# The one-hot of a group's places made ahead of the group's gathers, in the one-pass attention layer of a four-layer graph network

## The diff under test

GpSimd's loop over the groups issues the same instructions with the same waits. The wait for the places, the wait for the expansion two groups back and the one-hot now stand ahead of the wait for the ring and the group's four gathers.

```diff
         @block.gpsimd
         def _(pool):
             for g in range(groups):
+                pool.wait_ge(s_place[g % 2], (g // 2 + 1) * 16)
+                if g >= 2:
+
+                    pool.wait_ge(s_expanded, 2 * (g - 1))
+                nc.gpsimd.tensor_scalar(hotT[:, g % 2, :, :], place[:, g % 2, :].rearrange("p (q n) -> p q n", n=P),
+                                        k.part[:, 0:1], None, ALU.is_equal).then_inc(s_hotT, 1)
                 if g >= 2 * PER:
 
                     pool.wait_ge(s_used, 2 * (g - 2 * PER + 1))
...
                     pool.indirect_dma_start(got[:, slot(g) + q, 0:2 * D], None, k.kv_table,
                                             bass.IndirectOffsetOnAxis(ap=k.pair_step[:, s:s + 1], axis=0))\
                         .then_inc(s_got[g % (2 * PER)], 16)
-                pool.wait_ge(s_place[g % 2], (g // 2 + 1) * 16)
-                if g >= 2:
-
-                    pool.wait_ge(s_expanded, 2 * (g - 1))
-                nc.gpsimd.tensor_scalar(hotT[:, g % 2, :, :], place[:, g % 2, :].rearrange("p (q n) -> p q n", n=P),
-                                        k.part[:, 0:1], None, ALU.is_equal).then_inc(s_hotT, 1)
```

## The program it belongs to

```python
key_e = k_r[etype, src]
val_e = v_r[etype, src]
att = (q[dst] * key_e).sum(-1) * rel_pri[etype] / sqrt_dk
seg = dst * r + etype
m = jax.ops.segment_max(att, seg, num_segments=s)
ex = jnp.exp(att - m[seg])
den = jax.ops.segment_sum(ex, seg, num_segments=s)
alpha = ex / den[seg]
hmsg = jax.ops.segment_sum(alpha[..., None] * val_e, seg, num_segments=s)
```

## Baseline

| | |
|---|---|
| median of 3 runs | 8937.27 us (8931.68 to 8975.78) |
| profiled execution | 8929.03 us, span 8927.2 us |
| granted TensorE clock, mean of the span | 0.855 |
| TensorE, VectorE, GpSimd, ScalarE busy | 74%, 57%, 59%, 39% of the span |
| the changed one-hot (L977) | 208 instructions, 334.2 us busy, 1607 ns each |
| the layer's gathers (L970) | 832 instructions, 813.7 us busy, 978 ns each |

### Profiler output for the unedited kernel

How to read it: one execution, slowest core, us unless ns; L and a number is a source line. 1 busy time by engine, 2 the same in 40 slices (tenths; PEclk the granted TensorE clock), 3 DMA queues, 4 the chain that set the end, 5 groups by cost and what they waited for, 6 DMA issues and landing times. The chain is left out here.

```text
span 8927.2 us, 118301 instructions
## 1 busy us (share of the span) xinstructions
PE 6565.5 (74%) x26625; PEld 4174.1 (47%) x26625; DVE 5114.0 (57%) x11362; ACT 3478.5 (39%) x8516; POOL 5250.7 (59%) x5176
## 2 busy tenths in 40 slices
PE   1799976888888876477776677774788888855554
PEld 0355543444444445355554555553666663433333
DVE  6322227888888865566666666667555554133334
ACT  0111112333333321355554555552566663333333
POOL 0677746666666610277774577771577770177775
PEclk6899988999999988777777777777899999977777
DMA  0333325555555521455553555553444443333332
GB/s 13 99 121 121 126 106 180 154 148 153 153 152 151 153 79 41 113 151 149 155 151 105 164 150 150 154 152 95 121 130 130 130 121 128 139 104 104 104 104 76
DMA packets 619006, 1123.79 MB, mean 126 GB/s; under 512 B 248839, under 2 KB 365008, under 8 KB 606048
## 3 DMA queue, kind: packets, MB, share of 16 engines
q0 software_dynamic: 251328, 663.04, 26.2%
q1 hardware_dynamic: 353151, 446.27, 15.9%
q10 hardware_dynamic: 14112, 9.64, 0.4%
HBM read 922.45 MB, written 196.02 MB: 125 GB/s over the span
## 5 line engine op out<-in xcount | busy, mean ns | idle before, releaser
L1910 POOL DMA_INDIRECT ga_got<-h_table,src_at x1664 | 1706.2, 1025 | 1188.8 <-POOLq L1785 536.2
L1333 POOL DMA_INDIRECT ag_got<-kr_table,pair_step x832 | 792.6, 953 | 656.6 <-SPq L1310 403.3
L2047 PE MATMUL ga_ps_sum<-ga_got,ga_hot 128*128 128x264 f32 x3328 | 1134.9, 491 | 59.1 <-DVE ga_got L2122 30.8
L970 POOL DMA_INDIRECT hp_got<-kv_table,pair_step x832 | 813.7, 978 | 518.7 <-PE hp_ps_u L1111 209.4
L2659 POOL DMA_INDIRECT ml_got<-p_table,ml_at x832 | 792.9, 953 | 479.0 <-issue 251.5
L1365 PE MATMUL ag_sum<-ag_got,ag_hot 128*128 128x256 f32 x1664 | 597.2, 522 | 461.6 <-DMA ag_got<-kr_table,pair_step 459.4
L483 POOL DMA_INDIRECT sorted_rows<-step_w x782 | 749.4, 958 | 238.8 <-issue 238.8
L2047 PEld LDWEIGHTS ga_ps_sum<-ga_got,ga_hot 128*128 128x128 f32 x3328 | 734.0, 239 | 279.6 <-issue 88.1
L2141 DVE TENSOR_TENSOR acc<-acc,ga_ps_sum 128x264 f32 x1664 | 706.0, 424 | 263.3 <-PE ga_ps_sum L2047 145.0
L1401 DVE TENSOR_TENSOR acc<-acc,ag_sum 128x256 f32 x832 | 350.7, 422 | 690.2 <-PE ag_sum L1365 646.0
L1365 PEld LDWEIGHTS ag_sum<-ag_got,ag_hot 128*128 128x128 f32 x1664 | 411.4, 259 | 647.6 <-issue 401.7
(11 more groups left out here) (444 smaller groups left out, 12034.4 us busy)
## 6 DMA issues: line engine op xcount, KB each, us to landing
ga_place<-place_ext SPq DMA_DIRECT2D x416, 256.0 KB, 4.1
kv_table<-acc SPq DMA_DIRECT2D x49, 2048.0 KB, 7.3
hp_place<-place_ext SPq DMA_DIRECT2D x208, 256.0 KB, 3.5
kr_table<-rp_p_out SPq DMA_DIRECT2D x49, 1024.0 KB, 3.8
ga_got<-h_table,src_at POOLq DMA_INDIRECT x1664, 2.8
ml_attr<-in_edge_attr SPq DMA_DIRECT2D x832, 32.0 KB
hp_got<-kv_table,pair_step POOLq DMA_INDIRECT x832, 3.7
ml_got<-p_table,ml_at POOLq DMA_INDIRECT x832
```

The source lines that it names most:

```text
L970: pool.indirect_dma_start(got[:, slot(g) + q, 0:2 * D], None, k.kv_table, bass.IndirectOffsetOnAxis(ap=k.pair_step[:, s:s + 1], axis=0))\
L1333: pool.indirect_dma_start(got[:, kk % WAYS, q, 0:table_row], None, table, bass.IndirectOffsetOnAxis(ap=numbers[:, s:s + 1], axis=0)).then_ ...
L1910: pool.indirect_dma_start(got[:, slot(g) + q, :], None, k.h_table, bass.IndirectOffsetOnAxis(ap=k.src_at[:, s:s + 1], axis=0))\
L2047: mm(p_sum[:, q, 0:HROW], hot[:, g % 4, q, :], got[:, slot(g) + q, :], start=True, stop=True)\
```

## Timing with the edit

Run time went up by 4.9%.

| | before | after |
|---|---|---|
| median | 8936.39 us (4 runs) | 9385.24 us (9380.56 to 9392.67, 4 runs) |
| ratio, 95% interval | | 1.0493 [1.0462, 1.0524] |
| profiled span | 8927.2 us | 9390.9 us |
| first to last one-hot (L977, after: L969) | 1340.6 to 3183.6 us | 1341.1 to 3637.9 us |

The kernel became 449 us slower, where 324 us slower was forecast and 9325 us was the upper end of the range. The stretch from the first to the last one-hot went from 1843.0 to 2296.8 us, by 453.8 us; the profiled spans differ by 463.7 us. So nearly all of the loss lies in the layer that was changed. Over 51 blocks that is 8.9 us a block.

The account below looks back on a forecast made before the run. The prediction took VectorE's in-order path, busy 333.00 of 400 us, as the bound, with late gathers adding unfilled waiting: 51 blocks at 6.4 us give 326 us, 9263 us. It forecast 9260 us, range 9185 to 9325.

Parts of the forecast that it names:

- Which buffers hold the one-hot back: GpSimd's one-hots of a block's third and fourth group: two place buffers make them wait until the first and second are expanded.
- Late gathers: Block start: eight gathers behind GpSimd's wait, the last landing at 2341.1, 6.4 us after 2334.73; 326 us over 51 blocks.
- TensorE's clock, which the sum put at nothing: TensorE after VectorE's wait: no clock cost was given, only up to 1.5 us a block perhaps won back.
- up to 1.5 us a block may be won back: After VectorE's wait in each block: TensorE has caught up when VectorE goes on, regaining up to 1.5 us.
- The way to no slowdown: VectorE's 5.9 us idle a block vanishes while it waits, leaving 0.5 us a block, 8963 us; within 0.5% had chance 0.04.
- No one-hot that TensorE waits for comes earlier: GpSimd's one-hots for TensorE: its work is the same, the fourth one-hot comes at the same time, so nothing is gained.

## Afterwards

### Why the prediction was wrong

The direction and the main cause were right; the size was not. The forecast was 9260 us, in a range up to 9325, and the kernel took 9385.

**The main cause of the outcome: a wait now stands ahead of the gathers instead of behind them.** GpSimd works in program order. With two one-hot buffers, the third one-hot of a block can't be made before TensorE has expanded the block's first group, at the very end of the block before. The change put eight gathers, of the third and the fourth group, behind that wait. GpSimd idled 14.36 us there, and for the last 10 us of it the third group's places in the ring were free: TensorE was done with them at 2368.6 us of the trace, and the one-hot started at 2378.93. "PSUM — Partial Sum Buffer" of the Trainium skill, section "Engine vs sequencer instructions", calls GpSimd's queue strictly first in, first out. The trace agrees: no gather passed the waiting one-hot. VectorE's wait for gathers rose from one of 0.3 us to 325 us. With the same order but four buffers in which the one-hot is made in place, so that the wait is gone, the kernel took 8970.58 us: 415 of the 449 us were back. The same buffers with the one-hots behind the gathers took 9030.41 us, so it is not the order by itself that costs.

**Which buffers hold the one-hot back.** The prediction named GpSimd's two place buffers. What the third one-hot waits for is one of the two one-hot buffers, `hotT`, which TensorE must have read first. The wait is the same one, so nothing in the sum hangs on it.

**Late gathers: the step was right, and a little small.** The prediction read 6.4 us a block: eight gathers and two one-hots in a row, then 3.7 us to land. In the block that was looked at it was 6.8 us: the last gather was issued 0.2 us later against the third one-hot than the sum had it, and its data were used 3.98 us after issue, not 3.7. Over 51 blocks 6.8 us is about 350 us of the 449.

**The step that failed: TensorE's clock, which the sum put at nothing.** Of TensorE the prediction said only that "up to 1.5 us a block may be won back, since TensorE has caught up when VectorE goes on". At full clock that gain is there, but it is 0.5 us: with needless matmuls filling TensorE's idle stretches, a block at a granted clock of 1.00 took 24.54 us from the last score to the next block's third one-hot, against 25.01 us in a full-clock block before, and 40.72 us in all, against 34.52. The changed kernel took 28.34 us for the same stretch. After idle times of 4.25 and 3.51 us the granted clock was 0.50 for 11 us, and VectorE, which needs TensorE's small products in the softmax chain, waited for them: 140 and 78 us in the layer in place of 50 and 22. Half clock so costs 3.8 us a block. In the kernel before it cost 1.0 us (35.5 us a block on average against 34.5 at full clock), and the difference is 2.8 us a block, an estimate of about 140 us. The terms close: 6.8 late, less 0.5 won back, plus 2.8 for the clock is 9.1 us a block, and 8.9 were measured. That the clock is a cause and not only a companion shows when TensorE's idle stretches are filled: the needless matmuls, with everything else as in the changed kernel, brought the clock in the layer from 0.81 to 0.94 and the time down by 83 us, to 9302.03. The clock's whole share is probably more, as 36 of the 51 blocks still ran below full clock.

**The way to no slowdown did not open.** The prediction gave it as VectorE's 5.9 us of idle time a block absorbing the delay. The largest part of that idle time was the wait for expansions, 113.7 us between 1400 and 3150 us, and it gave up only 24.3 us, half a microsecond a block. Most of the rest that the profile puts down to a wait was for TensorE inside the chain, behind the late scores, and its two largest waits grew by 145 us.

**"No one-hot that TensorE waits for comes earlier" was right.** The fourth one-hot starts 6.76 us after the third (2385.69 less 2378.93), against 6.56 before. TensorE no longer waits for it, because it now waits for VectorE's late score of the third group.

**Where in the order the cost lies.** With the third group alone moved ahead the kernel took 9190.34 us (one run), 241 us over the kernel before beside it. With all but the third moved ahead it took 9167.58 us, 218 us over. The two make 459 us, near the 449 of the whole change, but they are made of different things. The third group's move delays the gathers and the fourth expansion. In the other, the fourth group's gathers came only 2.7 us late in a block, but TensorE idled 4.97 us ahead of the transpose, the clock fell to 0.83 in the layer, and VectorE's two large waits in the chain were 143 and 60 us, together nearly what they were in the whole change (140 and 78 us). That the two add up so nearly was not explained.

### What to carry to other kernels

On an engine that works in program order, list for each instruction what it waits for and when that is there, and put the one with the latest release last; a wait ahead of transfers delays the transfers too, and a buffer that removes the wait removes the question. When a change makes another engine stall, look for how long TensorE then idles, and add to the stall what its clock does behind it: price the stretch after the stall once at full and once at half clock, and take neither for granted. The time of a block whose granted clock is 1.00, in the kernel before and in the changed one, separates late work from the clock.

### What the runs showed of the hardware that was not expected

- A kernel with added, useless matmuls was faster: 9302.03 against 9385.24 us, with 19 more matmuls in each block (38 in the trace, which has two records for each).
- Filling some of TensorE's idle time bought no more than 9 us (9376.17 us with 14 matmuls a block); filling more bought 83 us.
- The matmuls of one group's expansion took 3.77 us at a granted clock of 0.50, after 7.20 us idle, and 1.99 us at full clock.
- Blocks with identical instructions and identical busy time of VectorE took 42.70 and 45.87 us, at a granted clock of 0.92 and 0.85.
- Among the gathers of this layer the page of the profile gives a median of 3.7 us (before) and 3.8 us (after) from issue to landing, but the last of four was used 3.98 and 4.47 us after its issue in the blocks looked at (of the changed kernel, and of the one with the third group put back).
